# The stage between the two layers: inverse sums spread by two transfers, and VectorE scales the last block

## The edit

The eight transfers that spread one block's inverse sums, one for each head, become two, one for each group of four heads. The last block's four multiplications by `z_wide` go from GpSimd, ahead of its product of chunk 3, to VectorE, ahead of its chunk 4 (SCALE). The inversion of the last block's sums moves from ahead of chunk 3 to ahead of chunk 2. The first three blocks are still scaled by GpSimd.

```diff
-INVERT = 3
+INVERT = 2
+SCALE = 4
 CHECK = 5
...
                 for g in range(NG):
-                    for c in range(HG):
-                        sp.dma_start(z_wide[c * HP:(c + 1) * HP, g, :],
-                                     z_inv_rows[g * HG + c:g * HG + c + 1, bass.ds(ib * IB, IB)].partition_broadcast(HP)).then_inc(z_inv_in, 16)
+                    sp.dma_start(z_wide[:, g, :], z_inv_rows[g * HG:(g + 1) * HG, bass.ds(ib * IB, IB)].unsqueeze(1).to_broadcast([HG, HP, IB])).then_inc(z_inv_in, 16)
...
-                pool.wait_ge(z_inv_in, ib * (H * 16) + H * 16)
+                pool.wait_ge(z_inv_in, ib * (NG * 16) + NG * 16)
...
             for c in range(NC):
-                if c == INVERT:
-                    pool.wait_ge(z_inv_in, NB * H * 16)
-                    for b in range(NH):
-                        for g in range(NG):
-                            cols = agg[:, g, (NB - 1) * IB + b * HALF:(NB - 1) * IB + (b + 1) * HALF]
-                            nc.gpsimd.tensor_tensor(cols, cols, z_wide[:, g, b * HALF:(b + 1) * HALF], ALU.mult).then_inc(agg_n_ready, 1)
                 pool.wait_ge(res_normed[0], c * TC + TC)
...
                         check(0, z_sb[:, :], z_tmp)
+                    if m == 0 and c == SCALE:
+                        dve.wait_ge(z_inv_in, NB * NG * 16)
+                        for b in range(NH):
+                            for g in range(NG):
+                                cols = agg[:, g, (NB - 1) * IB + b * HALF:(NB - 1) * IB + (b + 1) * HALF]
+                                nc.vector.tensor_tensor(cols, cols, z_wide[:, g, b * HALF:(b + 1) * HALF], ALU.mult).then_inc(agg_n_ready, 1)
                     residual(m, c)
```

## The program it belongs to

```python
attn = jax.nn.softmax(attn, axis=1)                       # 4096 x 4096 x 8 heads
h_out = jnp.einsum('ijh,jhd->ihd', attn, h).reshape(n, H * D)
y = h_out @ fuse_W.T + fuse_b
y = relu((y - mu) * rsqrt(var + LN_EPS) * ln_g + ln_b)
x = _layernorm(x + y)
x = _layernorm(x + _L1_gnn_ref(x, adj, H_v))              # scores x @ H_v, masked softmax, weights @ x
```

## Baseline

| | |
|---|---|
| median of 3 runs | 1719.55 us (1717.41 to 1721.67) |
| profiled execution: own time, span | 1721.6 us, 1719.8 us |
| busy share of the span | VectorE 90%, ScalarE 87%, TensorE 83%, GpSimd 53% |
| mean granted TensorE clock | 0.976 |
| transfers `z_wide<-z_inv_rows` in the whole run | 32 of 128 KB, median 4.3 us to landing |
| chain that ended last in 1378 to 1446 us, TensorE L596 | 15.9% |
| the same, VectorE L1177 | 14.2% |
| the same, transfer `agg<-adjT` | 9.5% |

### Its profile

One profiled execution on the slowest core, in us unless ns is written; L12 is line 12 of the kernel. 1 busy time (PEld: TensorE's weight loads), 2 busy tenths in 40 slices (PEclk: granted clock), 3 DMA queues, 4 the chain that ended last, 5 costly groups with the idle time before them and its releaser, 6 DMA issues.

```text
span 1719.8 us, 38042 instructions
## 1 busy us (share of the span) xinstructions
PE 1424.4 (83%) x13254; PEld 622.1 (36%) x13318; DVE 1551.4 (90%) x1570; ACT 1495.3 (87%) x1543; POOL 915.3 (53%) x674
## 2 busy tenths in 40 slices
PE   5888888888888888888888888888888875989987
PEld 3222222222222222222222222222222255989986
DVE  4999999999999999999999999999999976667665
ACT  2999999999999999999999999999999965766764
POOL 3666666666666667666666676666666721000000
PEclk8899999999999999999999999999999997999998
DMA  5011111111111211111112111111211115867764
GB/s 165 29 58 53 57 49 49 49 50 51 50 49 50 73 49 49 50 51 50 50 59 77 58 50 51 51 49 49 74 49 49 50 28 197 298 239 247 267 234 132
DMA packets 50131, 147.77 MB, mean 86 GB/s; under 512 B 6600, under 2 KB 15304, under 8 KB 50024
## 3 DMA queue, kind: packets, MB, share of 16 engines
q1 hardware_dynamic: 50008, 146.84, 25.4%
q10 hardware_dynamic: 64, 0.13, 0.1%
HBM read 144.26 MB, written 2.69 MB: 85 GB/s over the span
## 4 chain that ended last, share of the span: by engine, by line
DVE 39%; PE 33%; issue 22%; DVEq 2%; ACT 2%; DMA 1%; ACTq 0%; SPq 0%; POOL 0%
DVE big L975 35%; PE ps L657 12%; PE ps L529 10%; PE ps L536 5%; PE ps L550 5%; DVEq L973 2%; ACT big L833 1%; DVE big L1226 1%; PE ps L596 1%; DVE fifth L1177 1%; ACT big L847 1%; DVE big L1246 1%; DMA agg<-adjT 0%; DVEq L975 0%; PE ps L501 0%
## 5 line engine op out<-in xcount | busy, mean ns | idle before, releaser
L975 DVE SCALAR_TENSOR_TENSOR big<-ps,low_d,fifth 128x1024 f32<-128x1024 f32 x1024 | 1232.4, 1276 | 33.5 <-PE ps L536 31.8
L715 ACT ACTIVATE big<-big,w_exp 128x1024 f32<-128x1024 f32 x1024 | 1152.0, 1144 | 80.8 <-DVE big L975 55.9
L550 PE MATMUL ps<-big,h_tile 128*32 128x256 f32 x8192 | 629.9, 391 | 0.0
L536 PE MATMUL ps<-q_rows,pick_sb 24*128 24x512 bf16 x2048 | 399.6, 387 | 169.9 <-DVE big L975 169.9
L424 POOL TENSOR_TENSOR fifth<-fifth,adj_in 128x1024 f32<-128x1024 f32 x130 | 331.2, 2567 | 379.1 <-DVE fifth L889 379.1
L536 PEld LDWEIGHTS ps<-q_rows,pick_sb 24*128 24x128 bf16 x2048 | 96.2, 91 | 645.3 <-DVE big L975 562.2
L550 PEld LDWEIGHTS ps<-big,h_tile 128*32 128x32 f32 x8192 | 175.6, 108 | 226.7 <-issue 190.9
L657 PE MATMUL ps<-fifth,big 128*128 (+1 forms) x2048 | 241.3, 282 | 18.9 <-DVE big L1226 18.9
L431 POOL TENSOR_TENSOR rest<-rest 128x1024 bf16<-128x1024 f32 x130 | 246.9, 1899 | 10.2
L657 PEld LDWEIGHTS ps<-fifth,big 128*128 128x128 f32 x2048 | 239.9, 199 | 20.3 <-issue 15.6
L429 POOL TENSOR_TENSOR rest<-adj_in 128x1024 f32<-128x1024 f32 x130 | 246.0, 1892 | 0.0
(11 more groups left out here) (130 smaller groups left out, 315.7 us busy)
## 6 DMA issues: line engine op xcount, KB each, us to landing
adj_in<-adjT SPq DMA_DIRECT2D x128, 512.0 KB, 3.6
agg<-adjT SPq DMA_DIRECT2D x128, 512.0 KB, 4.6
z_wide<-z_inv_rows SPq DMA_DIRECT2D x32, 128.0 KB, 4.3
big<-xT SPq DMA_DIRECT2D x4, 512.0 KB, 5.4
adj_in<-x SPq DMA_DIRECT2D x4, 512.0 KB, 4.2
out<-big SPq DMA_DIRECT2D x8, 256.0 KB, 4.5
big<-pick SPq DMA_DIRECT2D x1, 512.0 KB, 6.9
q_rows<-part_dram SPq DMA_DIRECT2D x2, 192.0 KB
```

Of the source, the lines that this page charges most:

```text
L536: last = nc.tensor.matmul(z_ps[:, q, b, :], pick_sb[b * HP:b * HP + QT, h, :], q_rows[b * HP:b * HP + QT, ib * IB + b * HALF:ib * IB + (b ...
L550: last = nc.tensor.matmul(acc[c * HP:(c + 1) * HP, g, b, half * QUART:(half + 1) * QUART], h_tile[:, q, g * HG + c, :], weights[:, q, g * ...
L715: nc.scalar.activation(weights[:, q, h, :], weights[:, q, h, :], ACT.Exp, scale=w_exp[:, h:h + 1]).then_inc(weight_ready, 1)
L975: nc.vector.scalar_tensor_tensor(out=weights[:, q, h, :], in0=z_ps[:, q, :, :].rearrange("p b n -> p (b n)"), scalar=low_d[:, bass.ds((jt ...
```

## Forecast, written ahead of the run

VectorE's in-order chain of residuals and normalisations was taken to set the end of the stage between the layers; 3.9 us out and 3.8 us in gave no measurable change, 1719.4 us, range 1715.8 to 1722.6.

## Timing with the edit

The edit hardly moved the run time (+0.43%).

The kernel became slower: 1725.89 us median of six runs (1724.17 to 1728.73), beside 1718.15 us for the kernel before (1716.29 to 1721.67). The ratio is 1.0043, with a 95% interval of 1.0031 to 1.0056, so about 5 to 10 us more.

A forecast was written before the change was run, and what follows sets the result against it.

The forecast's parts named there:

- VectorE is freed of GpSimd's scaling: Stage between the layers: normalising operations and the check's first operation no longer held up by GpSimd, 2.9 and about 1.0 us gained.
- The check's second operation: VectorE's check between the layers: it overlaps a GpSimd product that stays, so its stretch was left in, no gain counted.
- VectorE's four scalings: Last block, on VectorE: four scalings of 512 columns at 0.6 to 0.7 us each, about 2.5 us added.
- The inversion one chunk earlier waits for the sums: VectorE's reciprocal: sums land at about 1397.9 us, VectorE would go on at 1397.03, about 0.8 us added.
- VectorE's scaling collides with GpSimd's product: VectorE's first scaling comes just as GpSimd starts its product: 0 to 1.2 us added, taken as 0.5.
- The spread sums are there in time: Last block: spread from about 1400.8 us, five to six us for two transfers until VectorE arrives at about 1407.5; no wait.
- The strongest way to a slower end: Each 512 KB transfer out of four rows spreads slowly, VectorE waits some 6 us, 1725.5 us; slower by over 0.3%: chance 0.04.

## Looking back

### Why the prediction was wrong

The forecast was no measurable change, 1719.4 us; the kernel took 1725.9 us beside 1718.2. The main cause, shown by runs: each of the two new transfers reads 4 rows, each broadcast to 32 partitions, and ran on 4 of the 16 DMA engines (mean busy share 25.7%, which is 4.1 engines, and four packets under way at once). They landed 13.6 us after the first issue, where the eight took 6.5 us, and VectorE, which now scales the last block itself and whose chain sets the end of this stage, stood idle for 6.18 us. With the eight transfers put back and all else of the change kept the kernel took 1718.68 us, as fast as before (ratio 0.9995, 95% interval 0.9986 to 1.0005); with the two transfers alone in the kernel before it took 1727.5 us, where the kernel before, timed beside these two, took 1719.7.

Point by point:

- *VectorE is freed of GpSimd's scaling, worth 3.9 us.* Right: four normalising operations went from 4.03 to 1.11 us and the check's first operation from 1.37 to 0.29 us, together 4.0 us. The check's second operation, which the forecast left as it was, took 1.39 us after 1.37.
- *VectorE's four scalings cost 2.5 us.* Right: 2.42 us.
- *The inversion one chunk earlier waits for the sums, 0.8 us.* Right: chunk 2 goes on 1.33 us later than before, counted from the normalisation ahead of it; 0.47 us of that is the inversion itself, which left chunk 3, so 0.86 us.
- *VectorE's scaling collides with GpSimd's product and loses 0.5 us.* The wrong engine: in the changed kernel VectorE came so late that the two did not meet; with the eight transfers put back, GpSimd's product of 1.27 us took 3.45 us beside VectorE's scaling, and VectorE's scaling took the same 2.50 us as without it. There it cost VectorE nothing.
- *The spread sums are there in time, five to six us after their issue.* This is the step that failed. Five to six us is about the longest that a transfer of 128 KB and one row took in the kernel before (2.3 to 5.6 us); the new ones are of 512 KB and four rows. VectorE arrived 7.4 us after the first issue, so with five to six us it would not have waited; the landing came after 13.6 us, and its wait was 6.18 us.

The sum of what is measured in the stage: 0.86 + 2.42 + 6.18 - 2.92 - 1.08 = 5.5 us. The whole stage became 6.0 us longer; 0.4 us of the rest lies in the score maximum at its end, whose three VectorE operations span 1.82 us in place of 1.40: they wait for TensorE in between, whose granted clock there was 0.50 (1.2 GHz) in place of 1.00 (2.4 GHz). The runs say 7.7 us, with an interval from 5 to 10.

The strongest way to a slower end had been named, slow spreading with a wait of some 6 us and a time of 1725.5 us, which is what came. It was given 4 chances in 100. No row of the profile before had a transfer of such a shape, so none bore out the five to six us, and an unpriced transfer on which the setting engine itself would wait deserved far more.

That the number of engines follows the rows that a transfer reads, and not its bytes, was tested with the changed kernel's bytes kept. Four transfers of two rows each ran on 2.0 engines (share 12.4%), landed after 24.4 us, and took 1734.65 us. Two transfers of sixteen rows each, the inverse sums having been written four times over, landed after 7.3 us and took 1720.59 us (ratio 1.0009, 0.9999 to 1.0019).

The Trainium skill, in "DMA: Bandwidth & Descriptors", section "Why a DMA increments its semaphore by 16 and not by 1", states that a transfer runs on the largest number of engines up to 16 that divides, on both its sides, the size of the slowest dimension longer than one. By that rule the new transfers have 4, and those of two rows have 2; the traces agree, with 4.1 and 2.0. By the same rule those of 16 rows have 16, and so do those of one row, whose first dimension longer than one is the 32 copies; the traces show 16 packets of 4 bytes for each of these transfers, where those of four and of two rows have 4 and 2.

### What to carry to other kernels

Count a transfer's engines before you merge transfers: in this kernel 4 rows spread to 128 partitions ran on four, and the eight transfers of one row that they replaced kept most of the sixteen busy. Fewer issues were worth nothing here: SyncE issued the block's transfers in 1.13 us in place of 3.59, and the data landed later. When a change moves the wait for a transfer onto the engine that sets the end, price that transfer by one of the same shape, and if no row has one, give the slow case a real chance.

### What the runs showed of the hardware

- The time from the first issue to the landing of the same 1 MB in packets of 4 KB: 24.4 us on two engines, 13.6 us on four, 7.3 us where two transfers of sixteen rows ran on more (share 64.6% over the window). Four busy engines moved 99 GB/s, two moved 50 GB/s: 24 to 25 GB/s for each engine in both. In the kernel before, with up to sixteen engines at work, a packet of 4 KB took longer, 0.24 us in place of 0.17.
- VectorE and GpSimd stopped each other when both worked from on-chip memory. Beside four GpSimd multiplications of 1.26 us, four VectorE operations took 4.03 us in place of 1.11; beside VectorE's multiplications, which had begun 0.16 us earlier, a GpSimd product took 3.45 us in place of 1.27. The Trainium skill, in "SBUF — State Buffer", section "Who interferes with whom", says that VectorE contends with GpSimd for a shared pair of ports when it has two inputs in that memory or works in a mode that uses both its ports, and of that mode, that whoever issues first gets the pair for the whole instruction. These rows agree that one waits the other out, but not that it waits for one instruction only: three of VectorE's four operations took 1.30 to 1.33 us, one operation of GpSimd each, while GpSimd's product lost 2.2 us to VectorE's four multiplications of 0.69 us.
